# A state-space scan: fp32 row-tile selection in place of bf16 parts, and work moved from VectorE to GpSimd and ScalarE

### Which function is being tuned?

```python
def _forward(x, W_in, conv_w, conv_b, W_x, W_dt, b_dt, A_log, D, W_out):
    xv = x @ W_in
    ...
    xv = jax.nn.silu(xv)                     
    ssm = xv @ W_x
    dt_raw = ssm[..., :DT_RANK]
    Bp = ssm[..., DT_RANK:DT_RANK + D_STATE]
    Cp = ssm[..., DT_RANK + D_STATE:]
    delta = jax.nn.softplus(dt_raw @ W_dt + b_dt)
    A = -jnp.exp(A_log)
    dA = jnp.exp(delta[..., None] * A)
    dBx = delta[..., None] * Bp[:, :, None, :] * xv[..., None]
    _, h = jax.lax.associative_scan(comb, (dA, dBx), axis=1)
    y = jnp.einsum('bldn,bln->bld', h, Cp)
    y = y + xv * D
    return y @ W_out

x = x + _layernorm(_L0_attn_ref(_layernorm(x), ...))
x = x + _layernorm(_L0_ffn_ref(_layernorm(x), ...))
x = x + _layernorm(_L1_attn_ref(_layernorm(x), ...))
x = x + _layernorm(_L1_ffn_ref(_layernorm(x), ...))
```

### What was edited?

The step size `delta` and `u_in` stay in fp32 and are selected from where they lie: the 32 channels of a set lie in 32 partitions, and the matmul reads just these rows (`tile_position=(at, 0)`), with a selection matrix of 32 rows. The three parts, their copies, subtractions and the 24 transfers a pair go away. GpSimd makes `delta` (an addition, with a Relu of `pre` by ScalarE ahead of it) and `u_in`, which VectorE made before, in two buffers each. The mean over the features is taken out of the output weights once, at the start of the layer, so that the layer norm of the scan's output needs only the sum of squares; ScalarE takes it with `accum_out`, and VectorE's statistics and aggregates go away. The loop order of VectorE's recurrences and drives is unchanged.

```diff
--- before.py
+++ after.py
@@ -89,7 +89,6 @@
             w_dt=keep("w_dt", [DR, DI]),
             w_conv=keep("w_conv", [P, TAPS, DI]),
             neg_a_r=keep("neg_a_r", [P, DHV, NS]),
-            sel_u=keep("sel_u", [P, 4, P], bf16),
             y_sel=keep("y_sel", [P, 4, 32]),
             w_bc=keep("w_bc", [P, 2, DHV, P]),
             consts=keep("consts", [P, dram["consts"].shape[1]]),
@@ -250,8 +249,6 @@
             w_x = c["w_x"].rearrange("p (f m) -> p f m", f=DHV)
             for r in range(4):
                 chain(dve.tensor_copy(c["y_sel"][:, r, 8 * r:8 * r + 8], of_eight[:, :]))
-                chain(dve.tensor_copy(c["sel_u"][:, r, :].rearrange("p (n e) -> p n e", e=8),
-                                      c["sel_cols"][:, 8 * r:8 * r + 8].unsqueeze(1).to_broadcast([P, NS, 8])))
                 which, hf = r // 2, r % 2
                 chain(dve.tensor_copy(c["w_bc"][:, which, hf, :].rearrange("p (n e) -> p n e", e=8),
                                       w_x[:, hf, which * NS:(which + 1) * NS].unsqueeze(2).to_broadcast([P, NS, 8])))
@@ -1443,11 +1440,10 @@
 
     with ExitStack() as ctx:
         s = semaphores(nc, ctx, "scan", """
-            cleared_pad x_loaded0 x_loaded1 a_t a_xt a_conv a_xc a_silu a_ssm a_dtr a_dt a_pre a_abs a_exp a_u1 a_log a_back a_lost a_soft
-            b_br b_cr b_b b_c b_delta b_u b_dh b_dr b_dm b_dl b_uh b_ur b_um b_ul
-            u_in0 u_in1 d_in0 d_in1 v_in0 v_in1
+            made cleared_pad x_loaded0 x_loaded1 a_t a_xt a_conv a_xc a_silu a_ssm a_dtr a_dt a_pre a_abs a_relu a_exp a_u1 a_log a_back a_lost a_soft
+            b_br b_cr b_b b_c b_delta b_u v_in0 v_in1
             n_u n_d n_da n_dbx n_h n_hc n_skip n_y n_yt
-            w_y2_loaded w_proj w_ob w_st w_mv w_ln w_neg w_rs w_nm w_on w_y3 w_stored""")
+            w_y2_loaded w_proj w_ob w_sq w_ln w_rs w_on w_y3 w_stored""")
         sb = lambda name, shape, dtype=fp32: ctx.enter_context(nc.sbuf_tensor(name, shape, dtype))
         two = lambda name, shape, dtype=fp32: [sb(f"{name}{n}", shape, dtype) for n in range(2)]
 
@@ -1461,13 +1457,11 @@
         one_up = sb("f_one_up", [P, DHV, STEP])
         log = sb("f_log", [P, DHV, STEP])
 
-        delta = sb("delta", [P, DHV, STEP])
-        u_in = sb("u_in", [P, DHV, STEP])
-        rest = sb("rest", [P, DHV, STEP])
-        d_hi, d_mid, d_lo = (sb(f"d_{n}", [P, DHV, STEP], bf16) for n in ("hi", "mid", "lo"))
-        u_hi, u_mid, u_lo = (sb(f"u_{n}", [P, DHV, STEP], bf16) for n in ("hi", "mid", "lo"))
-        d3 = two("d3", [P, DHV, 4, STEP], bf16)
-        u3 = two("u3", [P, DHV, 4, STEP], bf16)
+        delta = two("delta", [P, DHV, STEP])
+        u_in = two("u_in", [P, DHV, STEP])
+        row_of = sb("row_of", [P, 32])
+        sel = sb("sel_rows", [P, 4, P])
+        w_mean = sb("w_out_mean", [P, DHV])
         xvs = two("xvs", [P, DHV, STEP])
         b_rep = two("b_rep", [P, STEP])
         c_rep = two("c_rep", [P, STEP])
@@ -1481,24 +1475,20 @@
         ob = sb("w_ob", [P, TS, D])
         on = sb("w_on", [P, TS, D])
         y3 = sb("w_y3", [P, TS, D])
-        stats_w = sb("w_stats", [P, TS, 6])
-        mv_w = sb("w_mean_var", [P, TS, 2])
+        square = sb("w_square", [P, TS, D])
+        ssq = sb("w_ssq", [P, TS])
         ln_w = sb("w_ln", [P, TS])
         rs_w = sb("w_rstd", [P, TS])
-        nm_w = sb("w_shift", [P, TS])
-        neg_w = sb("w_neg", [P, TS])
-        hold = sb("c_hold", [P, 1])
 
         BD = [psum[:, 2 * n * 512:(2 * n + 2) * 512] for n in range(2)]
         DL, Y, G = [psum[:, n * 512:(n + 1) * 512] for n in (4, 5)], psum[:, 6 * 512:7 * 512], psum[:, 7 * 512:8 * 512]
-        x_loaded, u_in_sem, d_in_sem, v_in = ([s[f"{n}{i}"] for i in range(2)] for n in ("x_loaded", "u_in", "d_in", "v_in"))
+        x_loaded, v_in = ([s[f"{n}{i}"] for i in range(2)] for n in ("x_loaded", "v_in"))
         seq = lambda t: t.rearrange("p (b t) -> p b t", b=2)
         flat = lambda t: t.rearrange("p f t -> p (f t)")
         pair_of = lambda t: t.rearrange("p (i t) -> p i t", i=2)
         rows = lambda ap, at, lo=0: ap[bass.ds(at, STEP), lo:lo + D].rearrange("(j p) d -> p j d", p=P)
         w_x = c["w_x"].rearrange("p (f m) -> p f m", f=DHV)
         w_out = c["w_out"].rearrange("p (f m) -> p f m", f=DHV)
-        PARTS = 3 * 4 * 16
 
         def since(eng, sem, count):
 
@@ -1514,11 +1504,6 @@
         def sp_step(sp, k, half, p, a, b, states, o, fin):
             reg = lambda v: v if isinstance(v, int) else sp.snap(v)
             q = 1 - p
-
-            def spread(dst, src, part, sem):
-
-                for st in range(4):
-                    sp.dma_start(dst[part:part + 32, :, st, :], src[32 * st:32 * st + 32, :, :]).then_inc(sem, 16)
 
             if a and not (isinstance(k, int) and k == PAIRS - 1):
                 since(sp, s["a_t"], reg(k * 1))
@@ -1528,29 +1513,12 @@
                 sp.wait_ge(s["a_silu"], reg(k * 1))
                 since(sp, s["n_skip"], reg(k * 2 - 4))
                 sp.dma_start(xvs[q][:, :, :], xv[q][:, :, :]).then_inc(v_in[q], 16)
-
-                since(sp, s["n_u"], reg(k * NS - 2 * NS))
-                since(sp, s["n_d"], reg(k * (2 * NS) - 4 * NS))
-                sp.wait_ge(s["b_dh"], reg(k * 1))
-                spread(d3[q], d_hi, 0, d_in_sem[q])
-                sp.wait_ge(s["b_uh"], reg(k * 1))
-                spread(u3[q], u_hi, 0, u_in_sem[q])
             if fin:
                 sp.wait_ge(s["w_y3"], reg(k - 3))
                 sp.dma_start(rows(d["y3"], reg(k * STEP - 4 * STEP)), y3[:, :, :]).then_inc(s["w_stored"], 16)
             if o:
                 since(sp, s["w_y3"], reg(k - 3))
                 sp.dma_start(y2r[:, :, :], rows(d["yx"], reg(k * STEP - 3 * STEP))).then_inc(s["w_y2_loaded"], 16)
-            if b:
-                sp.wait_ge(s["b_dm"], reg(k * 1))
-                spread(d3[q], d_mid, 64, d_in_sem[q])
-                sp.wait_ge(s["b_dl"], reg(k * 1))
-                spread(d3[q], d_lo, 96, d_in_sem[q])
-                sp.wait_ge(s["b_um"], reg(k * 1))
-                spread(u3[q], u_mid, 64, u_in_sem[q])
-                sp.wait_ge(s["b_ul"], reg(k * 1))
-                spread(u3[q], u_lo, 96, u_in_sem[q])
-
 
         def pe_step(pe, k, half, p, a, b, states, o, fin):
             q, u = 1 - p, k - 2
@@ -1561,12 +1529,13 @@
                 if not (states if n < NS else b):
                     return
                 if n == NS:
-                    pe.wait_ge(u_in_sem[q], PARTS * (half + p))
+                    pe.wait_ge(s["b_u"], k)
                 since(pe, s["n_h"], first + n - 1)
                 hf, r, st = group(n)
                 for i in range(2):
-                    last = pe.matmul(BD[n % 2][:, i * STEP:(i + 1) * STEP], c["sel_u"][:, r, :], u3[p if n < NS else q][:, hf, st + i, :],
-                                     start=True, stop=True)
+                    at = 32 * (st + i)
+                    last = pe.matmul(BD[n % 2][:, i * STEP:(i + 1) * STEP], sel[at:at + 32, r, :], u_in[p if n < NS else q][at:at + 32, hf, :],
+                                     start=True, stop=True, tile_position=(at, 0))
                 last.then_inc(s["n_u"], 1)
 
             def d_row(n):
@@ -1574,11 +1543,13 @@
                 if not (states if n < NS else b):
                     return
                 if n == NS:
-                    pe.wait_ge(d_in_sem[q], PARTS * (half + p))
+                    pe.wait_ge(s["b_delta"], k)
                 hf, r, st = group(n)
                 for i in range(2):
+                    at = 32 * (st + i)
                     since(pe, s["n_da"], 2 * first + (2 * n + i - 1))
-                    pe.matmul(DL[i], c["sel_u"][:, r, :], d3[p if n < NS else q][:, hf, st + i, :], start=True, stop=True).then_inc(s["n_d"], 1)
+                    pe.matmul(DL[i], sel[at:at + 32, r, :], delta[p if n < NS else q][at:at + 32, hf, :],
+                              start=True, stop=True, tile_position=(at, 0)).then_inc(s["n_d"], 1)
 
             def y_quad(i):
 
@@ -1707,9 +1678,8 @@
                     act.activation(b_rep[q][:, :], G, ACT.Copy).then_inc(s["b_b"], 1)
                 if n == 1 and fin:
 
-                    act.wait_ge(s["w_mv"], k - 3)
-                    act.activation(ln_w[:, :], mv_w[:, :, 1], ACT.Ln, bias=EPS).then_inc(s["w_ln"], 1)
-                    act.activation(neg_w[:, :], mv_w[:, :, 0], ACT.Copy, scale=-1.0).then_inc(s["w_neg"], 1)
+                    act.wait_ge(s["w_sq"], k - 3)
+                    act.activation(ln_w[:, :], ssq[:, :], ACT.Ln, bias=EPS, scale=1.0 / D).then_inc(s["w_ln"], 1)
                     act.wait_ge(s["w_ln"], k - 3)
                     act.activation(rs_w[:, :], ln_w[:, :], ACT.Exp, scale=-0.5).then_inc(s["w_rs"], 1)
                 if n == 2 and o:
@@ -1718,27 +1688,15 @@
                     act.wait_ge(s["b_cr"], k)
                     since(act, s["n_hc"], NS * k - 2 * NS)
```

(86 more changed lines are left out.)

### What did one profiled run look like?

One profiled execution on the slowest core, in us unless ns is written; L12 is line 12 of the kernel. 1 busy time (PEld: TensorE's weight loads), 2 busy tenths in 40 slices (PEclk: granted clock), 3 DMA queues, 4 the chain that ended last, 5 costly groups with the idle time before them and its releaser, 6 DMA issues. The chain is left out here.

```text
span 2490.3 us, 38675 instructions
## 1 busy us (share of the span) xinstructions
PE 1882.9 (76%) x11636; PEld 958.4 (38%) x11637; DVE 1768.9 (71%) x3740; ACT 1531.2 (61%) x2852; POOL 1176.5 (47%) x750
## 2 busy tenths in 40 slices
PE   3687887787788766299467877888888788765997
PEld 0354454455444543299422222222222222212543
DVE  4655666555666532267419999999999999995886
ACT  1576666676766642177446666666666666544876
POOL 1112112121211210168627898898899989971000
PEclk7899899899999976599768998899899988887998
DMA  3010000010000000122112111111111211103432
GB/s 139 13 31 23 23 23 26 24 34 28 22 23 18 20 25 9 43 69 84 62 43 55 43 47 47 47 46 46 50 47 51 57 49 46 47 13 89 98 94 72
DMA packets 129583, 113.66 MB, mean 46 GB/s; under 512 B 14560, under 2 KB 116112, under 8 KB 129056
## 3 DMA queue, kind: packets, MB, share of 16 engines
q1 hardware_dynamic: 122656, 93.71, 14.0%
q0 software_dynamic: 6784, 18.10, 2.2%
HBM read 38.01 MB, written 27.61 MB: 26 GB/s over the span
## 5 line engine op out<-in xcount | busy, mean ns | idle before, releaser
L1844 POOL TENSOR_TENSOR hc<-h,c_rep 128x1024 f32<-128x1024 f32 x256 | 613.6, 2412 | 108.8 <-DVE h L1805 99.6
L1805 DVE TENSOR_TENSOR_SCAN h<-decay,bank 128x1024 f32<-128x1024 f32 x256 | 572.6, 2268 | 0.0
L1690 ACT ACTIVATE decay<-bank,neg_a_r 128x510 f32<-128x510 f32 x512 | 322.8, 683 | 275.6 <-PE bank L1581 274.8
L1796 DVE TENSOR_TENSOR bank<-bank,b_rep 128x1024 f32<-128x1024 f32 x256 | 303.3, 1215 | 52.3 <-PE bank L1568 52.2
L1568 PE MATMUL bank<-u,sel_u 128*128 128x512 bf16 x512 | 173.9, 425 | 191.0 <-DVE h L1805 185.9
L665 ACT ACTIVATE es<-bank 128x384 f32<-128x384 f32 x512 | 210.0, 501 | 120.7 <-PE bank L470 120.7
L1014 POOL DMA_INDIRECT rows_in_dram<-row,idx x64 | 66.4, 1037 | 424.0 <-DVE row L957 409.4
L445 PE MATMUL bank<-xt,w_a 128*128 128x512 f32 x224 | 144.9, 741 | 67.0 <-DVE rot_b L823 31.7
L1581 PE MATMUL bank<-d,sel_u 128*128 128x512 bf16 x512 | 178.6, 428 | 2.9 <-ACT decay L1690 1.5
L1568 PEld LDWEIGHTS bank<-u,sel_u 128*128 128x128 bf16 x512 | 34.3, 99 | 370.3 <-DVE h L1805 320.4
L1595 PE MATMUL bank<-hc,y_sel 128*32 128x512 f32 x1024 | 148.0, 652 | 4.6 <-POOL hc L1844 4.6
(11 more groups left out here) (343 smaller groups left out, 4382.7 us busy)
## 6 DMA issues: line engine op xcount, KB each, us to landing
r_tw<-r_o_t SPq DMA_DIRECT2D x96, 128.0 KB, 2.3
xvs<-xv SPq DMA_DIRECT2D x16, 512.0 KB, 3.0
xs<-rows_in_dram SPq DMA_DIRECT2D x72, 68.0 KB
w<-in_w_dram SPq DMA_DIRECT2D x2, 2048.0 KB
x_in<-in_x_dram SPq DMA_DIRECT2D x16, 256.0 KB
xlb_dram<-xl SPq DMA_DIRECT2D x16, 256.0 KB
xlb_m<-xlb_dram SPq DMA_DIRECT2D x16, 256.0 KB
x_m<-in_x_dram SPq DMA_DIRECT2D x16, 256.0 KB
```

Source lines behind the costliest of these rows:

```text
L1690: act.activation(decay[n % 4][:, i, :, 1:], seq(DL[i])[:, :, 1:], ACT.Exp, scale=c["neg_a_r"][:, hf, g:g + 1]).then_inc(s["n_da"], 1)
L1796: dve.tensor_tensor(pair_of(BD[n % 2]), pair_of(BD[n % 2]), b_rep[p if n < NS else q][:, :].unsqueeze(1).to_broadcast([P, 2, STEP]), ALU.m ...
L1805: dve.tensor_tensor_scan(flat(h[n % 4]), decay[n % 4].rearrange("p i b t -> p (i b t)"), BD[n % 2], 0.0, ALU.mult, ALU.add).then_inc(s["n_ ...
L1844: pool.tensor_tensor(hc[n % 4][:, :, :], h[n % 4][:, :, :], c_rep[p][:, :].unsqueeze(1).to_broadcast([P, 2, STEP]), ALU.mult).then_inc(s[" ...
```

### What were the times without the change?

| | before |
|---|---|
| time, median of 3 executions | 2499.78 us (2488.57 to 2500.3) |
| the profiled execution's own time | 2492.03 us |
| its span | 2490.3 us |
| PE busy | 1882.9 us (76%) |
| VectorE (DVE) busy | 1768.9 us (71%) |
| ScalarE (ACT) busy | 1531.2 us (61%) |
| GpSimd (POOL) busy | 1176.5 us (47%) |

### What happened to the run time?

New time over old: 1.0388, so slower.

The change makes the kernel slower: 2588.37 us (median of 9 executions, 2582.49 to 2602.78) against 2493.18 us (10 executions). The ratio is 1.0388, with a 95% interval of 1.0362 to 1.0414. The profiled execution has a span of 2590.4 us, 100.1 us more than before.

A forecast was written before the change was run, and what follows sets the result against it. VectorE was taken to bound the scan: 2500 less 61 (work off VectorE) less 4 (splitting) plus 24 (selection waits) gives 2459, rounded up to 2462 us, 8 times in 10 between 2434 and 2494 us.

The forecast's parts named there:

- VectorE sets the pace of the scan: Scan stage, 1310 to about 2250 us: VectorE busy about 96% from 1400 to 2000 us, 58.5 us a pair, 16 pairs.
- VectorE gets rid of 3.8 us a pair, 61 us in all: Scan: u product, step size, four statistics and aggregates leave VectorE, 4.0 us a pair by means, 3.8 by sums; about 61 us.
- A selection of 1.0 to 1.1 us in fp32, as row tiles overlap: TensorE in the scan: four passes for one, row tiles side by side; a selection pair takes 1.0 to 1.1 us, was 0.61.
- The strongest way to the other side: Row tiles do not overlap, selection 1.9 us, TensorE bounds at about 62 us a pair, about 2550 us; slower had 0.10.
- 1.5 us of waits a pair, 24 us in all: Scan: the second drive of each two waits a little for its selection on TensorE; 1.5 us a pair, 24 us added.
- ScalarE is off the path: Scan: ScalarE loses four copies and gains a Relu and four squares, claimed to be off the path; no time added.
- The splitting leaves the start of the scan, 4 us: Start of the scan: the splitting and its transfers go away, worth about 4 us.

### Why was the prediction wrong?

TensorE spreads two values over the 16 states by a matmul with a selection matrix, for each of the 16 groups of a pair of sequences: the step size, from which ScalarE makes the decay, and u, which VectorE multiplies by B (its "drive") ahead of each recurrence. The main cause of the outcome is that these selections run in fp32, in four passes. Put alone on the kernel before, in place of the splitting in bf16 parts, this costs 71 us (2568.0 against 2497.4 us); taken out of the changed kernel by selecting rounded values in one bf16 pass, with the same row tiles, it gives back 122 us (2466.2 against 2588.4 us). The second cause is that ScalarE's Relu and squares were put behind the softplus at the end of a pair: spread over the next pair's first groups, the kernel takes 2550.2 us, 38 us less. With both taken away it takes 2451.5 us, 45 us under the kernel before. A lower clock is not needed for the loss: with the fp32 selection alone the granted clock in the scan was 0.91 of full, as before.

**Forecast of 2462 us, between 2434 and 2494.** Measured: 2588.4 us, a ratio of 1.039. Slower by over 0.5% had been given one chance in ten.

**VectorE sets the pace of the scan.** Right for the kernel before: 2.2 us of waits in a pair of 58.9 us. The prediction took this for granted after the change too, with a small wait added, and did not add up TensorE for its own forecast. By its own lengths (32 selections a pair, each from 0.61 to 1.05 us) TensorE's busy time, 47.8 us a pair, would have become an estimated 62 us, more than VectorE had left.

**VectorE gets rid of 3.8 us a pair, 61 us in all.** Too high by 0.5 to 1.3 us a pair. Without its waits for the selection a pair takes 56.7 us before, and 54.2 and 53.4 us in the two kernels that have ScalarE's block spread, the one with fp32 and the one with one-pass selections (61.5 less 7.3, 56.5 less 3.1): 2.5 to 3.3 us less. Adjacent operations overlap by some 0.09 us, which a sum of lengths does not see. The relief is real: with both causes away the kernel is 45 us under the kernel before, and even with the long fp32 selections, relief and spread block together give 18 us (2550.2 against 2568.0 us).

**A selection of 1.0 to 1.1 us in fp32, as row tiles overlap.** Right: 1.09 us alone and 1.22 us with the step size's beside it, at the full clock, against 0.60 us. The strongest way to the other side was that the tiles don't overlap, TensorE gains 27 us a pair and becomes the bound at 62 us a pair, and the time is 2550 us. Its condition did not hold. TensorE became too long all the same, so it is luck that 2550 us came nearer than the forecast. Its sum does not come out either: 27 us on TensorE's 47.8 us make 75 us a pair, not 62. The Trainium skill, "TensorEngine Tiling (Array Packing)", Key Properties, says that different tiles can load weights and multiply in parallel. The timeline agrees: four fp32 matmuls on four row groups were done in 1.13 us. The Trainium skill, "FP8 and Floating Point Precision", TensorE Precision Notes, gives true fp32 four passes. The trace agrees in direction: one pass in place of them cut the selection of u from 1.22 to 0.41 us, where both selections run together.

**1.5 us of waits a pair, 24 us in all.** This is the step that failed. The waits went from 2.2 to 10.8 us a pair, 8.6 us more, or 138 us in 16 such pairs. With 54.1 us left for the rest of a pair, that gives 64.9. The estimate set one selection's length against one drive of 1.2 us. But TensorE works in order, and two things stand around each selection:

- The step size's selection of the next group. Where the two run together at the full clock, they take 1.1 to 1.3 us in most groups, little more than the 1.05 us that both took one after the other before. Where the step size's has to wait for a decay, they run apart and take 2.3 to 2.8 us at the full clock, and 4.5 us at 1.2 GHz. This is so in 4 of 16 groups, and in part in a fifth.
- The y sums, convolutions and projections, which were already fitted into the time of two recurrences and two drives. TensorE's busy time a pair rose from 47.8 to 58.7 us, more than VectorE's own 54.1 us. Doubling the bf16 selections of the kernel before, at a full clock and with nothing else changed, raised it to 55.5 us and cost 42 us.

Changes between row tiles and other forms are not a third. The weights for the y sums start 0.76 us after the last weight load where the fp32 selection stands in front, and mostly 0.42 us in the kernel before. But behind the same row tiles in one pass it is 0.23 us, and the kernel before has 0.76 us too where another fp32 matmul, without row tiles, stands in front:

```profile
1695.89 0.16 PEld L1595 LDWEIGHTS bank<-hc,y_sel 128*32 128x32 f32 x8 [0.42 <-issue]
```

```profile
1699.30 0.16 PEld L1566 LDWEIGHTS bank<-hc,y_sel 128*32 128x32 f32 x8 [0.76 <-issue]
```

```profile
1699.82 0.16 PEld L1566 LDWEIGHTS bank<-hc,y_sel 128*32 128x32 f32 x8 [0.23 <-issue]
```

```profile
1446.61 0.16 PEld L1595 LDWEIGHTS bank<-hc,y_sel 128*32 128x32 f32 x8 [0.76 <-issue]
```

The rows are, in this order, from the kernel before, the changed kernel, the kernel with one-pass selections, and the kernel before behind the other fp32 matmul; all are at the full clock. In each place the matmuls of the y sums follow those in front without a gap. So this idle time of the weight load goes with the passes of the matmul in front, and not with the row tiles. The Trainium skill, "TensorEngine Tiling (Array Packing)", Key Properties, says that changing the tiling mode (not only the tile) drains the engine. The rows agree as far as the load starts later the longer the matmul in front is; no run here took the changes of form alone.

**ScalarE is off the path.** Wrong at one place. ScalarE's total fell, and that was all the prediction looked at. But about 3 us of Relu and squares stood ahead of one decay, and through TensorE's order this cost VectorE 4.25 us before one drive of each pair; spread, 1.13 us are left.

**The splitting leaves the start of the scan, 4 us.** Not seen. The first recurrence started 1.4 us later than before; in the other kernels it came between 4 us earlier and 7 us later, so the traces settle no such small term.

**What the sum becomes.** Change of a pair: the rest of it 56.7 to 54.1 us, the waits 2.2 to 10.8 us; so 6.0 us longer, and 15 intervals make 90 us, beside 88.2 measured between the first and the last recurrence. The last layer gives 10 us more.

Open: how the 29 us between doubling the bf16 selections (42 us) and the fp32 selection alone (71 us) divide. TensorE's busy time a pair is nearly the same in both, 55.5 and 55.0 us. Those two kernels differ in the row tiles, in where the two selections run apart, in the splitting and in the clock; the last layer has about 9 of them.

### What carries over to other kernels?

Before work is moved off the bounding engine, ask whether the next one still fits: sum the in-order engine that feeds it (here TensorE at 47.8 of 58.9 us a pair) with the new lengths, and compare it with what the relieved engine will need (here 54.1 us), not with what it needed. A short operation between two dependent ones is costed with all that stands ahead of it in its queue and with the waits of its neighbours, not by its own length. An engine that is idle on average can still hold the path for one block: place new work where no later instruction of a feeding chain waits behind it.

### What did the runs show of the hardware that was not expected?

The granted clock did not order itself by TensorE's load. With the bf16 selections issued twice, the clock was 1.00 in the scan, at its upper level of 2.4 GHz throughout; the kernel before had 0.90 to 0.92 with 191 us of the scan at 1.2 GHz, the changed kernel 0.87 with 287 us of the scan at 1.2 GHz, and the one-pass kernel 0.78 to 0.84 with 382 us. TensorE's busy time a pair in these four was 55.5, 47.8, 58.7 and 44.6 us. The two fastest kernels had the lowest clock, and the changed kernel, with the most work on TensorE, a lower one than the kernel before. What makes the clock fall in one kernel and not in the other was not found out.

The last layer, whose code is the same in all kernels, differed too. From the end of the scan layer to the end of the program, the window of the changed kernel, then that of the kernel with doubled selections:

```profile
2349.00:2590.00 241.00, 194.81 (x792) 100.85 (x792) 162.83 (x587) 159.67 (x297) 13.39 (x17) 0.86 0.36 89
```

```profile
2311.00:2539.00 228.00, 186.61 (x792) 96.23 (x792) 162.97 (x587) 157.86 (x295) 13.29 (x17) 0.90 0.38 94
```

The same number of instructions takes 13 us longer, at a lower clock. This last stretch was 238 to 241 us in the three kernels with fp32 row tiles in the scan, and 228 to 230 us in the four others. Each is one profiled execution, and why the scan's form should reach into the last layer's clock was not found out.
